# VectorE in pairs of gathers: one weights instruction for two, four window numbers per register load, pieces spread anew, own rows stored by head

### What is the reference?

```python
x = x + gnn(layernorm(x), edge_index, W, att_src, att_dst, bias)
x = x + ffn(layernorm(x), weight, bias)

# gnn
xp = (x @ W).reshape(N, H, C)
e = leaky_relu(a_src[src] + a_dst[dst], 0.2)
ee = exp(e - segment_max(e, dst)[dst])
alpha = ee / segment_sum(ee, dst)[dst]
out = relu(segment_sum(xp[src] * alpha, dst) + bias)

# ffn: rows and weights on a 6-bit grid with one scale for each 32 elements
out = (xq * xs) @ (wq * ws).T + bias
```

### Which lines change?

The edge weights of two gathers are made by one instruction of 512 elements per partition instead of two of 256. The window numbers are read from memory into registers four at a time instead of one at a time. The order on VectorE is now: add, weights of a pair, add, pieces, with pieces only after every second gather; their turns are new, and so is the order on ScalarE. PE's transposes and products come later (`TURN_AT` 28 to 32, `MULTIPLY_AT` 34 to 40), and the last tile's pieces begin 20 turns behind the last gather instead of 5. The split of the second bias leaves the place ahead of the first add and is done in seven steps between gathers. The projected rows in f32 (`d_own`) are stored by head in four DMAs of 1 KB pieces, in the order in which the sums lie, and loaded by one DMA of whole rows; before, the store was in whole rows and the load in four DMAs of 1 KB pieces. VectorE and ScalarE share the clearing of the sums in a new proportion.

```diff
-TURN_AT, MULTIPLY_AT = 28, 34
+TURN_AT, MULTIPLY_AT = 32, 40
...
+            def own_place(tile, q, first, behind):
+                return d_own[tile * P + first * WIN:tile * P + behind * WIN, q * C:(q + 1) * C].rearrange("(h n) c -> n h c", n=WIN)
+
+            def by_head(rows, q, first, behind):
+                return rows[q * WIN:(q + 1) * WIN, first * C:behind * C].rearrange("n (h c) -> n h c", c=C)
...
-                sp.dma_start(d_own[to, :], own_row[t % 2][:, :]).then_inc(xp_out[t % 2], 16)
+                for q in range(TILE_WINS):
+                    sp.dma_start(own_place(order[t], q, 0, HEADS), by_head(own_row[t % 2], q, 0, HEADS)).then_inc(xp_out[t % 2], 16)
...
-    MIX_AT, MIX_B_AT, X1_AT, STATS_AT, ROOT_AT, SCALE_AT, GRID_AT, RESCALE_AT, LOW_AT = 1, 2, 14, 15, 17, 19, 20, 23, 30
-    AHEAD = 4
+    MIX_AT, MIX_B_AT, X1_AT, STATS_AT, ROOT_AT, SCALE_AT, GRID_AT, RESCALE_AT, LOW_AT = 1, 3, 11, 13, 17, 19, 25, 29, 35
+    AHEAD = 2
+    BIAS_AT = 4
     OPENED = 1
-    BEGIN = READY[0:LAST] + [READY[LAST] + 5]
+    BEGIN = READY[0:LAST] + [READY[LAST] + 20]
...
-        CLEAR = ((KC * D, 15 * D), (18 * D, 18 * D), (15 * D, WINS * AW))
+        CLEAR = ((KC * D, 33 * D // 2), (33 * D // 2, WINS * AW))
...
-                found.setdefault(BEGIN[r] + at, []).append(r)
+                found.setdefault(PAIR * -(-(BEGIN[r] + at) // PAIR), []).append(r)
...
-                at = row_of(r)
-                for h in range(HEADS):
-                    sp.dma_start(
-                        own_row[r % 2][h * WIN:(h + 1) * WIN, 0:wins(r) * C].rearrange("n (q c) -> n q c", c=C),
-                        d_own[bass.ds(at, wins(r) * WIN), h * C:(h + 1) * C].rearrange("(q n) c -> n q c", n=WIN)).then_inc(own_in[r % 2], 16)
+                sp.dma_start(own_row[r % 2][:, :], d_own[bass.ds(row_of(r), P), :]).then_inc(own_in[r % 2], 16)
...
-            def weights(k):
-
-                p, u = k // PAIR, k % PAIR
-                if u == 0 and p >= WB:
-                    dve.wait_ge(slot_done, PAIR * (p - WB + 1))
+            def weights(p):
+
+                k = PAIR * p
                 dve.wait_ge(hot_ready, k // HOTS + 1)
-                made = nc.vector.tensor_tensor(
-                    out=wgt[p % WB][:, u, :, :].rearrange("p v (n b) -> p v n b", b=2),
-                    in0=hot[k // HOTS % HB][:, k % HOTS, :].rearrange("p (n b) -> p n b", b=2).unsqueeze(1)
-                    .to_broadcast([P, V, WIN // 2, 2]),
-                    in1=numT16[:, k, :, :].unsqueeze(2).to_broadcast([P, V, WIN // 2, 2]), op=ALU.mult)
-                if u == PAIR - 1:
-                    made.then_inc(wgt_ready, 1)
-
-            def window_of(k):
-                return dve.value_load(tile_row[0:1, k:k + 1])
+                shape = [P, PAIR, V, WIN // 2, 2]
+                nc.vector.tensor_tensor(
+                    out=wgt[p % WB].rearrange("p k v (n b) -> p k v n b", b=2),
+                    in0=hot[k // HOTS % HB][:, k % HOTS:k % HOTS + PAIR, :].rearrange("p k (n b) -> p k n b", b=2).unsqueeze(2).to_broadcast(shape),
+                    in1=numT16[:, k:k + PAIR, :, :].unsqueeze(3).to_broadcast(shape), op=ALU.mult).then_inc(wgt_ready, 1)
+
+            def windows_of(k):
+                return nc.values_load_multi_w_load_instructions(tile_row[0:1, k:k + HOTS], engines=(mybir.EngineType.DVE,), min_val=0, max_val=WINS - 1,
+                                      skip_runtime_bounds_check_because="window numbers are made in this range")[1]
...
-            for k in range(AHEAD):
-                weights(k)
-            nc.vector.memset(flat[:, CLEAR[0][0]:CLEAR[0][1]], 0.0).then_inc(cleared, 1)
-            split_bias()
-            dve.wait_ge(cleared, 4)
-            w = window_of(0)
-            for k in range(SLOTS_ALL):
-                add(k, w)
-                if k + 1 < SLOTS_ALL:
-                    w = window_of(k + 1)
-                soon = k + AHEAD
-                if soon < SLOTS_ALL:
-                    if soon % HOTS == 0 and soon + HOTS < SLOTS_ALL:
-                        one_hots(soon // HOTS + 1)
-                    weights(soon)
+            for p in range(AHEAD):
+                weights(p)
+            own.link(nc.vector.memset(flat[:, CLEAR[0][0]:CLEAR[0][1]], 0.0))
+            dve.wait_ge(cleared, 1)
+            w = windows_of(0)
+            for k in range(0, SLOTS_ALL, PAIR):
+                add(k, w[k % HOTS])
+                if k % HOTS == PAIR and (k // HOTS + 2) * HOTS < SLOTS_ALL:
+                    one_hots(k // HOTS + 2)
+                if k // PAIR + AHEAD < SLOTS_ALL // PAIR:
+                    weights(k // PAIR + AHEAD)
+                add(k + 1, w[k % HOTS + 1])
+                if k % HOTS == PAIR and k + PAIR < SLOTS_ALL:
+                    w = windows_of(k + PAIR)
+                if BIAS_AT <= k < BIAS_AT + 7 * PAIR:
+                    split_bias((k - BIAS_AT) // PAIR)
                 for turns, do in due:
-                    for r in turns.get(k + 1, ()):
+                    for r in turns.get(k + PAIR, ()):
                         do(r)
...
-            for r in range(LAST):
+            for r in range(TILES):
                 move(r, 0)
                 if r >= 1:
+                    grid(r - 1)
+                if r < LAST:
+                    move(r, 1)
+                if r >= 1:
                     high(r - 1)
+                deviation(r)
                 if r >= 2:
                     final(r - 2)
                 if r >= 1:
                     open_product(r - 1)
-                move(r, 1)
-                if r == LAST - 1:
-                    move(LAST, 0)
-                deviation(r)
                 norm(r)
-                if r == LAST - 1:
-                    deviation(LAST)
-                grid(r)
-            norm(LAST)
-            final(LAST - 2)
-            open_product(LAST - 1)
-            high(LAST - 1)
             grid(LAST)
```

More of the change, by code:

```diff
@@ L1055, in _ @@
                 sp.wait_ge(xp_kept, LAST + 2 + 2 * half)
-                sp.dma_start(d_own[to, cols], own_row[j][:, cols]).then_inc(xp_out[j], 16)
+                for q in range(TILE_WINS):
+                    sp.dma_start(own_place(order[LAST], q, 2 * half, 2 * half + 2),
+                                 by_head(own_row[j], q, 2 * half, 2 * half + 2)).then_inc(xp_out[j], 16)
             for j in range(2):
-                sp.wait_ge(xp_out[j], 32 * (len(range(j, TILES, 2)) + (1 if j == LAST % 2 else 0)))
+                sp.wait_ge(xp_out[j], 16 * (1 + TILE_WINS) * (len(range(j, TILES, 2)) + (1 if j == LAST % 2 else 0)))
         @block.gpsimd
@@ L1466, in keep @@
                 if t >= 2:
-                    act.wait_ge(xp_out[j], 32 * (t // 2))
+                    act.wait_ge(xp_out[j], 16 * (1 + TILE_WINS) * (t // 2))
                 nc.scalar.activation(xp[j][:, 0, :], xp_ps[j][:, :], ACT.Copy, scale=half_scale[:, :])
@@ L1552, in _ @@
             j = LAST % 2
-            act.wait_ge(xp_out[j], 32 * (LAST // 2))
+            act.wait_ge(xp_out[j], 16 * (1 + TILE_WINS) * (LAST // 2))
             for half in range(2):
@@ L1744, in gather_and_finish @@
             landed.append(16 * arrivals[j])
-        CLEAR = ((KC * D, 15 * D), (18 * D, 18 * D), (15 * D, WINS * AW))
-        own_loads = lambda r: sum(16 * HEADS for n in range(r % 2, r + 1, 2)) + 16 * (r % 2)
+        CLEAR = ((KC * D, 33 * D // 2), (33 * D // 2, WINS * AW))
+        own_loads = lambda r: 16 * (r // 2 + 1 + r % 2)
         halves = lambda r: ((0, 2), (2, 4)) if r < LAST else ((0, 2), (2, 2))
@@ L1765, in load_own @@
                 if r == 1:
-                    sp.wait_ge(cleared, 4)
+                    sp.wait_ge(cleared, 3)
                 if r >= 2:
                     sp.wait_ge(x1_ready, r - 1)
-                at = row_of(r)
-                for h in range(HEADS):
-                    sp.dma_start(
-                        own_row[r % 2][h * WIN:(h + 1) * WIN, 0:wins(r) * C].rearrange("n (q c) -> n q c", c=C),
-                        d_own[bass.ds(at, wins(r) * WIN), h * C:(h + 1) * C].rearrange("(q n) c -> n q c", n=WIN)).then_inc(own_in[r % 2], 16)
+                sp.dma_start(own_row[r % 2][:, :], d_own[bass.ds(row_of(r), P), :]).then_inc(own_in[r % 2], 16)
             def load_x(r):
@@ L1830, in one_hots @@
             def one_hots(b):
-                if b >= HB:
-                    dve.wait_ge(slot_done, HOTS * (b - HB + 1))
                 shape = [P, HOTS, WIN // 2, 2]
@@ L1867, in mix @@
                 n = wins(r)
+                if r == 0:
+                    dve.wait_ge(cleared, 3)
                 t = LAST if r == LAST else dve.value_load(order_i[0:1, r:r + 1], min_val=0, max_val=SORTED - 1)
@@ L1934, in low, with split_bias @@
                     in1=xqT[:, 0, :, :].rearrange("p c n -> p (c n)"), op0=ALU.mult, op1=ALU.subtract).then_inc(low_ready, 1)
-            def split_bias():
+            def split_bias(step):
```

(46 more changed lines are left out.)

### Where does the old version spend its time?

The page is one execution under the profiler, slowest core; times in us unless marked ns, Lnnn a source line. Parts: engine busy times, 40 slices in busy tenths (PEclk is TensorE's granted clock), DMA queues, the critical chain, the costliest instruction groups (busy, mean ns, idle before and its releaser), DMA issues.

```text
span 1517.1 us, 35191 instructions
## 1 busy us (share of the span) xinstructions
PE 1099.4 (72%) x12460; PEld 601.2 (40%) x12485; DVE 1011.0 (67%) x2457; ACT 659.4 (43%) x887; POOL 692.8 (46%) x668
## 2 busy tenths in 40 slices
PE   7995557587799794456677677777777777777745
PEld 5774224344344342233333334433344333343322
DVE  7998447676687256466667677777776777777750
ACT  3663636575445354233333333333434443333461
POOL 1001660544223634555556666566566666665200
PEclk9997878898899896558878899889988888998968
DMA  6783454443235428788889898989889888989500
GB/s 234 269 299 101 111 192 136 148 148 126 84 126 209 154 83 269 248 255 297 279 286 306 294 297 291 310 284 297 293 279 292 287 302 284 281 286 293 182 34 20
DMA packets 126468, 340.01 MB, mean 224 GB/s; under 512 B 33001, under 2 KB 46329, under 8 KB 126042
## 3 DMA queue, kind: packets, MB, share of 16 engines
q0 software_dynamic: 75104, 212.15, 42.5%
q1 hardware_dynamic: 47834, 124.73, 24.3%
q10 hardware_dynamic: 3360, 0.91, 0.2%
HBM read 331.05 MB, written 56.04 MB: 255 GB/s over the span
## 4 chain that ended last, share of the span: by engine, by line
PE 22%; DVE 15%; issue 11%; DVEq 6%; DMA 4%; ACT 2%; another core or an unknown queue 1%; POOL 1%; POOLq 0%; ACTq 0%
PE fmm_ps L2110 9%; PE sum_ps L2082 9%; DVE acc L1863 5%; DMA xg<-d_xp,tables 4%; DVEq L1863 4%; DVE tables L1846 2%; PE sum_ps L2085 2%; DVE fscale L1919 2%; PE ftr_ps L2094 1%; DVE acc L1886 1%; DVEq L1855 1%; PE fmm_ps L2107 1%; POOL xg L1818 1%; ACT own_row L2000 1%
## 5 line engine op out<-in xcount | busy, mean ns | idle before, releaser
L1818 POOL DMA_INDIRECT xg<-d_xp,tables x291 | 300.5, 1033 | 219.5 <-PE sum_ps L2085 146.8
L1863 DVE TENSOR_TENSOR acc<-sum_ps,acc 128x258 f32 x488 | 207.6, 425 | 234.6 <-PE sum_ps L2085 119.5
L2110 PE MATMUL fmm_ps<-wdT,xqT 128*128 128x512 f16 x1200 | 319.5, 411 | 5.7 <-issue 5.5
L2082 PE MATMUL sum_ps<-xg,tables 128*32 128x256 f16 x3552 | 188.8, 318 | 174.6 <-DVE tables L1846 67.3
L1596 PE MATMUL xp_ps<-acc 128*128 128x512 f16 x1152 | 285.0, 399 | 26.9 <-issue 19.2
L2000 ACT ACTIVATE own_row<-acc,ratio 32x256 f32<-32x256 f32 x392 | 197.9, 505 | 123.1 <-issue 62.7
L1818 POOL DMA_INDIRECT acc<-d_xp,tables x187 | 197.6, 1057 | 112.0 <-PE sum_ps L2085 55.6
L2082 PEld LDWEIGHTS sum_ps<-xg,tables 128*32 128x32 f16 x3552 | 81.7, 104 | 272.3 <-issue 123.3
L1596 PEld LDWEIGHTS xp_ps<-acc 128*128 128x128 f16 x1152 | 112.8, 101 | 163.8 <-issue 49.8
L2110 PEld LDWEIGHTS fmm_ps<-wdT,xqT 128*128 128x128 f16 x1200 | 115.1, 104 | 157.0 <-issue 53.2
L2082 PE MATMUL sum_ps<-acc,tables 128*32 128x256 f16 x2304 | 116.6, 300 | 47.3 <-issue 27.2
(11 more groups left out here) (353 smaller groups left out, 1629.1 us busy)
## 6 DMA issues: line engine op xcount, KB each, us to landing
d_xnT<-acc SPq DMA_DIRECT2D x25, 512.0 KB, 3.6
wdT<-in_x_dram SPq DMA_DIRECT2D x24, 512.0 KB, 4.9
acc<-d_xnT SPq DMA_DIRECT2D x24, 512.0 KB
d_xp<-acc SPq DMA_DIRECT2D x24, 512.0 KB
d_own<-acc SPq DMA_DIRECT2D x24, 512.0 KB
own_row<-d_own SPq DMA_DIRECT2D x96, 128.0 KB
tables<-d_lo SPq DMA_DIRECT2D x33, 320.0 KB
xr<-in_x_dram SPq DMA_DIRECT2D x16, 512.0 KB
```

What stands on the lines that cost most here:

```text
L1818: nc.gpsimd.indirect_dma_start(out=xg[j].rearrange("p a n -> p (a n)"), out_offset=None, in_=d_xp, in_offset=bass.IndirectOffsetOnAxis(ap= ...
L1863: nc.vector.tensor_tensor(out=to, in0=sum_ps[k % SB][:, 0:AW], in1=to, op=ALU.add).then_inc(added, 1)
L2082: nc.tensor.matmul(s[h * WIN:(h + 1) * WIN, 0:C], wgt[p % WB][:, u, a * HEADS + h, :], xg[j][:, b, h * C:(h + 1) * C], start=(i == 0), sto ...
L2110: last = nc.tensor.matmul(mm_ps[:, cols], xqT[:, a, c, :], wdT[:, c, b, cols], start=False, stop=(c == KC - 1 and a == 1), skip_group_chec ...
```

### How fast was the old version?

| what | value |
|---|---|
| median of three runs | 1510.73 us (1510.52 to 1514.97) |
| the profiled execution's own time | 1518.85 us |
| its span | 1517.1 us |
| busy: PE, VectorE, ScalarE, GpSimd | 72%, 67%, 43%, 46% |
| granted TensorE clock, mean | 0.848 of full speed |
| DMA q0 (gathers), q1 | 42.5%, 24.3% of 16 engines' span |
| chain of waits: PE, VectorE, issue | 22%, 15%, 11% |
| chain: VectorE's queue, of that at the add (L1863), at the register load (L1855) | 6%; 4%, 1% |
| last add into the sums | about 1432 us |

### What was predicted before the run?

No engine is full; a ring of VectorE's weights, PE's sums and VectorE's adds bounds the gather stage. Minus 30 (VectorE's savings), minus 3 (bias split), plus 6 (end), 0 (stores and loads): 27 us less, 1484 us, range 1452 to 1512.

### Faster or slower?

Change in run time: -0.69%.

The changed kernel took 1504.92 us (median of 11 runs, 1500.63 to 1512.27), the kernel of before on the same chip 1516.97 us (1510.52 to 1519.25). The ratio is 0.9931, with a 95% interval of 0.9913 to 0.9949: faster by 0.7%. On a second chip, where the kernel of before took 1497.84 us, it was 1491.16 us, ratio 0.9951 (0.9929 to 0.9972).

What follows compares the result with a forecast made beforehand.

Steps and rivals of the forecast that it cites:

- The step that failed: Gather stage: of VectorE's 58 us saved by weights instruction and register loads, half reaches the path, minus 30 us.
- A weights instruction of 512 elements takes about 420 ns: VectorE, gather stage: one instruction of 512 replaces two taking 580 ns, saving 79 ns a gather, 38 us over 488.
- Half of it was to reach the path: Gather stage: half of the 58 us saved on VectorE was counted as shortening the path.
- A quarter of the idle time before the adds: VectorE before the adds: of 0.17 us idle a gather, a quarter goes with the dropped register loads, 20 us.
- Minus 30 us for both together: Gather stage: the weights instruction's 38 us and the register loads' 20 us, counted by half.
- A gather buffer is free again only when VectorE has added the sums: Gather loop: VectorE makes weights, PE sums, VectorE adds, and only then is the buffer free; no size given.
- That ring: Gather loop taken as a circle of VectorE's weights, PE's sums, VectorE's adds and the freed gather buffer; no size.
- Weights complete one add earlier would stall PE less: Gather stage: a pair's weights are ready one add earlier, so VectorE's long pieces stall PE less; no separate size.
- The DMA share leaves at best 0.17 us a gather: Gather stage: 1.69 us a gather at a DMA share of 0.90 limits the gain to 0.17 us a gather.
- The bias split moved: minus 3 us: Start and loop: the split leaves the front of the first add, returning partly as work in the loop; minus 3 us.
- Later products and a later last tile: plus 6 us: End: products come 6 gathers later, last tile's pieces 15 turns later; partly hidden by half-idle PE, plus 6 us.
- The other side: Rival: gather transfers pace the loop, its rate stays and later products lengthen the end, 1520 us; no chance of its own.

### Why was the prediction wrong about the cause and the size, and right about the direction?

**The main cause.** The changed kernel took 1504.92 us against 1516.97, and the gain of 0.5 to 0.7% comes from the bounds checks of the window numbers, which left VectorE's queue with the new form of the register load. The change names them nowhere but in an argument of that call. Three kernels without the checks took 0.9951 (the changed kernel), 0.9951 (weights made in two instructions again) and 0.9948 (488 single loads) of the time of the kernel of before. The two with the checks put back took 1.0001 (single loads) and 1.0002 (single loads, and weights in two instructions). The interval of 1.0001 reaches down to 0.9969, so this rests on the five together; the closest pair, single loads with and without the check, is 1.0001 and 0.9948.

In the kernel of before, the queue spent about 0.60 us ahead of each add: a load of 303 ns, two register operations of 57 and 190 ns, two assertions of 23 ns. With the load left and the check gone it was 0.36 us, and that hid: the adds sat idle behind it for 0.6 us in all, and PE waited 2.6 us for adds where it had waited 17.8 us with the checks. What is shown is the price of the checks beside a load ahead of every add. By which waits it reaches the end is argued.

**Point by point.** The step that failed is the one that gave VectorE's savings their worth. The prediction took 38 us for the weights instruction and 20 us for the register loads, let half of the 58 us reach the path, and so had minus 30 us. The runs show that neither saving, given back by itself, is worth anything that can be measured (both at once without the checks were not measured), and that the gain came from a part of the queue's work that the sum does not name. That the direction came out right is luck.

- *A weights instruction of 512 elements takes about 420 ns, which saves 79 ns a gather, 38 us.* It took 419 ns: the term was right to 1 us. *Half of it was to reach the path*: none did that could be measured. With the weights in two instructions again and all else of the change kept, the ratio stayed at 0.9951.
- *A quarter of the idle time before the adds belongs to the register loads that go, 20 us.* This reading failed too. With 488 single loads and no check the ratio was 0.9948, the same as with 122 loads of four. I took the idle time for loads and address work and did not ask what the address work was. The rows at the add's own line, with 676 assertions for 338 adds between 800 and 1380 us, would have shown it before. Nor was the idle time a measure of the gain: between 800 and 1380 us it was 58.2 us in the kernel of before and 31.4 and 16.3 us in the two changed kernels with the checks back, all at the same time, and at most 1.5 us without the checks.
- *Minus 30 us for both together* made the forecast too large: the whole sum came to 27 us, where 12 us was measured, and 7 us on a second chip. The idle time that ended was replaced by other: VectorE's total idle time before adds even rose, from 193.6 to 210.3 us.
- *A gather buffer is free again only when VectorE has added the sums.* The program says otherwise: GpSimd waits for PE's sums of that buffer and not for the add. VectorE holds PE up by the weights, and by the adds only once all four buffers of sums are full; PE's waits for adds came to 6.1 us in the kernel of before. That ring gave VectorE's time too direct a way to the gathers.
- *Weights complete one add earlier would stall PE less.* They do: 77.3 to 22.4 us. But the kernel of before with this alone was at 0.9994 (0.9972 to 1.0016), with PE's waits for weights at 11.9 us. In the changed kernel PE's pauses put down to the instruction stream rose from 69.1 and 17.4 us to 84.5 and 35.1 us at the two lines of the sums' matmuls.
- *The DMA share leaves at best 0.17 us a gather.* With half the bytes gathered the share fell from 0.88 to 0.58, and the interval beyond gather 120 was 1.669 us against 1.671. There the share is no bound; the first 120 gathers, which did gain, are where the transfers count.
- *The bias split moved: minus 3 us.* The first add came 7.6 us earlier and the first gather 1.6 us, which is less than the 4 us by which the first gather differs between kernels that are the same up to there. What the term is worth is not shown.
- *Later products and a later last tile: plus 6 us.* The end after the last add grew by 2 us: PE was busy 28.98 instead of 19.82 us of the 40 from 1440 us, which fits moved work that filled idle time.
- *The other side*, an unchanged pace and a longer end, 1520 us, came half true: the end grew, by 2 us, and the pace changed by little a gather, 1.721 to 1.697 us from gather 120 to 470, which is still 8.5 of the 14.1 us of the span.

What stays open is what holds that pace. VectorE's 39 us given back, half the bytes left out and a third of the products left out each moved it by about 0.01 us or less, from 1.671 to 1.673, 1.669 and 1.660 us, in one trace each. A third of the sums' matmuls left out, 8 of PE's instructions a gather, moved it by 0.056 us. Without a third of the products PE's granted clock fell from 0.88 to 0.83; that this took back what the lighter load had gained is argued. GpSimd's issue of the gathers was not tested.

### What carries over to other kernels?

Look at what an engine's queue executes at the line of an instruction (register operations, assertions, loads), not only at the instruction: here a bounds check beside a load of 303 ns ahead of every add was worth 0.5%, and the instruction that everyone looks at, with its 39 us of saved time, nothing that could be measured. In a loop where several engines wait for one another in turn, an engine's saved time is not the kernel's; take that engine's savings back one at a time before the gain is put down to the largest of them. A wait that shrinks in the profile is no gain until the interval of the loop shrinks too: here PE's waits for weights fell from 77.3 to 11.9 us in one kernel and its time stayed.

### What did the hardware show that was not expected?

**One load of four registers costs little more than a load of one**: 343 ns against 303 ns. The Trainium skill, in "Runtime: NRT & Kernel Launch", section "Instruction fetch mechanics", gives about 200 ns for a register even in bulk; by that four would take some 800 ns, an estimate from that page, and this case's traces do not agree. The page tells of registers loaded from HBM, and the window numbers here lie in SBUF, which may be the difference.

**PE runs short of something inside its own stream.** The changed kernel's PE, where it does several gathers without products between them (idle time before an instruction in brackets):

```profile
891.27 0.50 PE L2087 MATMUL sum_ps<-xg,tables 128*32 128x256 f16 x12
891.60 0.18 PE L2090 MATMUL sum_ps<-tables 128*32 128x2 f16 x4
892.15 0.41 PE L2087 MATMUL sum_ps<-acc,tables 128*32 128x256 f16 x6 [0.38 <-issue]
892.91 0.38 PE L2087 MATMUL sum_ps<-acc,tables 128*32 128x256 f16 x5 [0.34 <-issue]
893.66 0.27 PE L2087 MATMUL sum_ps<-acc,tables 128*32 128x256 f16 x1 [0.38 <-issue]
893.69 0.25 PE L2090 MATMUL sum_ps<-tables 128*32 128x2 f16 x4
894.42 0.33 PE L2087 MATMUL sum_ps<-xg,tables 128*32 128x256 f16 x4 [0.48 <-issue]
895.19 0.32 PE L2087 MATMUL sum_ps<-xg,tables 128*32 128x256 f16 x4 [0.44 <-issue]
```

At 891.27 us twelve matmuls go in 0.5 us; from 892.15 us on, four to six at a time, one batch every 0.75 to 0.77 us, in the middle of a gather, where the program has no wait. These pauses stay with half the bytes gathered: between 800 and 1380 us PE's idle time put down to the instruction stream at L2087 was 70.6 us there and 66.8 us in the changed kernel on a chip of the same speed, so load on the DMA engines is not their cause. The same section of the Trainium skill, in "Runtime: NRT & Kernel Launch", holds that fetching instructions is mostly hidden. From 891.7 to 897.0 us, across these pauses, no queue that carries instructions moved a packet, so none of them is the wait for one to arrive. What they are stays open.

**With less work, PE had a lower clock.** With a third of the products left out the granted clock was 0.83 from 900 to 1100 us, against 0.88, that is, more of the time at 1.2 instead of 2.4 GHz. A matmul of the products took 446 instead of 413 ns in the mean, and PE was busy for 150.85 us where it had been for 156.38. Over the whole kernel the clock was 0.829, where no other execution of this case was under 0.841. It is one execution.
